# Two of sixteen base blocks moved behind the routed blocks of an expert phase

## The diff under test

The order of the blocks becomes 14 base blocks, 39 routed ones (N_0 = 14 to N_1 = 53) and the last two base blocks. The first two gathered tiles are both transposed in step 13, the others two steps ahead of their use as before. There are six buffers for the routed results instead of four; the block of zeros moves into a free part of `raw` to make room. GpSimd adds the base results in two pieces: 14 tiles where it added 16, and two tiles at the end. The load of the next phase's weights and bias, which overwrites the base weights, moves from the middle of the phase to its end, and the load of `goes` from tile 6 to tile 8.

```diff
--- before.py
+++ after.py
@@ -1223,10 +1223,25 @@
     NM = E_IN // P
     N_LUT, LW, N_PIECE = 16, 536, 8
     LK_OPS = 2 * N_LUT
+    N_0 = NT - 2
+    N_1 = N_0 + N_BLK
     N_ALL = NT + N_BLK
+    N_Y = 6
     base = 16
     n_s = 6
     W = N_EXP + n_s
+
+    def routed(n):
+        return N_0 <= n < N_1
+
+    def gathers(n):
+        if n == N_0 - 1:
+            return (0, 1)
+        return (n + 2 - N_0,) if 2 <= n + 2 - N_0 < N_BLK else ()
+
+    def tile_of(n):
+        return n if n < N_0 else n - N_BLK
+
     with Phase(core, tag) as ph:
         own = core.lend(f"{tag}_own", [P, NT, D], F32, 4 * KD * NT * P)
         wall = ph.sb("wall", [P, N_EXP * E_COLS])
@@ -1235,10 +1250,9 @@
         SU = ph.sb("SU", [P, 2, E_IN])
         H = ph.sb("H", [P, 2, E_IN])
         HT = ph.sb("HT", [P, 2, NM, P])
-        Yb = ph.sb("Yb", [P, 4, D])
+        Yb = ph.sb("Yb", [P, N_Y, D])
         ids = ph.sb("ids", [P, 2 * NT], I32)
         goes = ph.sb("goes", [P, N_BLK], I32)
-        zero = ph.sb("zero", [P, D])
         upper = ph.sb("upper", [P, P])
         ones = ph.sb("ones", [P, P])
         const = ph.sb("const", [P, 16 + 64 + N_BLK])
@@ -1265,6 +1279,7 @@
         free = base + E_COLS
         piece = [core.raw[:, free + i * LW:free + (i + 1) * LW] for i in range(2)]
         term = [core.raw[:, free + (2 + i) * LW:free + (3 + i) * LW] for i in range(3)]
+        zero = core.raw[:, free + 5 * LW:free + 5 * LW + D]
         UG = ph.ps("UG", [P, 2, 2, 512])
         TX = ph.ps("TX", [P, 512])
         TH = ph.ps("TH", [P, 512])
@@ -1300,7 +1315,7 @@
         ht_done = ph.sem("ht_done")
         y_ready = ph.sem("y_ready")
         y_done = ph.sem("y_done")
-        y_stored = [ph.kept_sem(f"y_stored{i}") for i in range(4)]
+        y_stored = [ph.kept_sem(f"y_stored{i}") for i in range(N_Y)]
         ids_in = ph.sem("ids_in")
         blank_in = ph.sem("blank_in")
         marked = ph.kept_sem("marked")
@@ -1348,7 +1363,7 @@
                 e.dma_start(const[:], core.arrays["l1_const"].partition_broadcast(P)).then_inc(const_in, 16)
                 e.wait_ge(zero_set, 1)
                 e.dma_start(gathered.rearrange("(b p) c -> p b c", p=P),
-                            zero[:].unsqueeze(1).broadcast_to([P, N_BLK, D])).then_inc(zeroed, 16)
+                            zero.unsqueeze(1).broadcast_to([P, N_BLK, D])).then_inc(zeroed, 16)
                 e.dma_start(lut[:], core.arrays[table].partition_broadcast(P)).then_inc(lut_in, 16)
                 for n in range(2):
                     load_piece(e, n)
@@ -1363,12 +1378,9 @@
                 for b in range(N_BLK):
                     need(e, tx_ready, b - 3)
                     e.dma_start(Xg[:, b % 4, :], gathered[b * P:(b + 1) * P, :]).then_inc(xg_in[b % 4], 16)
-                    if b == 6:
+                    if b == 8:
                         e.wait_ge(marked, 16 * 2 * NT)
                         e.dma_start(goes[:], owner.rearrange("(b p) o -> p (b o)", p=P), allow_slow_non_contiguous=True).then_inc(goes_in, 16)
-                        e.wait_ge(y_ready, NT)
-                        core.load_raw(e, next_raw)
-                        core.load_bias(e, next_bias)
                     if b in stores:
                         store_piece(e, stores[b])
                     if b - 1 in stores and stores[b - 1] + 2 < N_PIECE:
@@ -1376,10 +1388,13 @@
                 store_piece(e, N_PIECE - 1)
                 for i in range(2):
                     e.wait_ge(piece_out[i], 16 * (N_PIECE // 2))
+                e.wait_ge(y_ready, N_ALL)
+                core.load_raw(e, next_raw)
+                core.load_bias(e, next_bias)
 
             @block.gpsimd
             def _(e):
-                e.memset(zero[:], 0.0).then_inc(zero_set, 1)
+                e.memset(zero, 0.0).then_inc(zero_set, 1)
                 e.memset(ones[:], 1.0).then_inc(tri_set, 1)
                 e.wait_ge(tri_set, 1)
                 e.affine_select(out=upper[:], in_=ones[:], compare_op=ALU.is_gt, fill=0.0,
@@ -1397,30 +1412,32 @@
                         e.indirect_dma_start(out=owner, out_offset=bass.IndirectOffsetOnAxis(ap=slots[:, j, t:t + 1], axis=0),
                                              in_=ids[:, j * NT + t:j * NT + t + 1], in_offset=None).then_inc(marked, 16)
                 e.wait_ge(scattered, 16 * 2 * NT)
-                e.wait_ge(y_done, NT)
-                e.tensor_tensor(core.X[:], core.X[:], own[:], ALU.add).then_inc(own_added, 1)
+                e.wait_ge(y_done, N_0)
+                e.tensor_tensor(core.X[:, 0:N_0], core.X[:, 0:N_0], own[:, 0:N_0], ALU.add).then_inc(own_added, 1)
                 e.wait_ge(goes_in, 16)
                 for b in range(N_BLK):
-                    n = NT + b
+                    n = N_0 + b
                     e.wait_ge(y_done, n + 1)
                     e.indirect_dma_start(out=results, out_offset=bass.IndirectOffsetOnAxis(ap=goes[:, b:b + 1], axis=0),
-                                         in_=Yb[:, n % 4, :], in_offset=None).then_inc(y_stored[n % 4], 16)
-                for i in range(4):
-                    e.wait_ge(y_stored[i], 16 * len(range((i - NT) % 4, N_BLK, 4)))
-                e.wait_ge(own_added, 1)
+                                         in_=Yb[:, b % N_Y, :], in_offset=None).then_inc(y_stored[b % N_Y], 16)
+                e.wait_ge(y_done, N_ALL)
+                e.tensor_tensor(core.X[:, N_0:NT], core.X[:, N_0:NT], own[:, N_0:NT], ALU.add).then_inc(own_added, 1)
+                for i in range(N_Y):
+                    e.wait_ge(y_stored[i], 16 * len(range(i, N_BLK, N_Y)))
+                e.wait_ge(own_added, 2)
 
             @block.tensor
             def _(e):
                 def rhs(n, off, a, cols):
-                    return core.raw[:, base + a:base + a + cols] if n < NT else wall[:, bass.ds(off + a, cols)]
+                    return wall[:, bass.ds(off + a, cols)] if routed(n) else core.raw[:, base + a:base + a + cols]
 
                 def ups(n, off):
                     need(e, h_done, n - 1)
-                    if n >= NT:
-                        e.wait_ge(xt_done, n - NT + 1)
+                    if routed(n):
+                        e.wait_ge(xt_done, n - N_0 + 1)
                     for side, ready in enumerate((gate_ready, up_ready)):
                         for k in range(KD):
-                            x = XTf[:, k, n * P:(n + 1) * P] if n < NT else XTb[:, n % 2, k, :]
+                            x = XTb[:, n % 2, k, :] if routed(n) else XTf[:, k, tile_of(n) * P:(tile_of(n) + 1) * P]
                             mm = e.matmul(UG[:, n % 2, side, :], x, rhs(n, off, k * KI + side * E_IN, E_IN),
                                           start=(k == 0), stop=(k == KD - 1))
                         mm.then_inc(ready, 1)
@@ -1455,19 +1472,19 @@
                 mm.then_inc(lg_ready, 1)
                 offs = {}
                 for n in range(N_ALL + 2):
-                    if n == NT:
+                    if n == N_0:
                         e.wait_ge(w_at_done, 1)
                         e.wait_ge(wall_in, 16 * N_EXP)
                     if n < N_ALL:
-                        if n >= NT:
-                            offs[n] = e.value_load(w_at[0:1, n - NT:n - NT + 1], min_val=0, max_val=(N_EXP - 1) * E_COLS)
+                        if routed(n):
+                            offs[n] = e.value_load(w_at[0:1, n - N_0:n - N_0 + 1], min_val=0, max_val=(N_EXP - 1) * E_COLS)
                         ups(n, offs.get(n))
                     if 0 <= n - 1 < N_ALL:
                         hidden_t(n - 1)
                     if 0 <= n - 2:
                         downs(n - 2, offs.get(n - 2))
-                    if NT <= n + 2 < N_ALL:
-                        gathered_t(n + 2 - NT)
+                    for b in gathers(n):
+                        gathered_t(b)
                     if n == 2:
                         e.wait_ge(tri_set, 2)
                         e.wait_ge(chosen_done, 1)
@@ -1496,16 +1513,16 @@
                     if 0 <= n - 2:
                         m = n - 2
                         e.wait_ge(y_ready, m + 1)
-                        if m < NT:
-                            dst = own[:, m, :]
+                        if routed(m):
+                            r = m - N_0
+                            dst = Yb[:, r % N_Y, :]
+                            need(e, y_stored[r % N_Y], 16 * (r // N_Y))
                         else:
-                            dst = Yb[:, m % 4, :]
-                            need(e, y_stored[m % 4], 16 * ((m - NT) // 4))
+                            dst = own[:, tile_of(m), :]
                         e.activation(dst, Y[:, m % 2, 0:D], ACT.Copy).then_inc(y_done, 1)
-                    b = n + 2 - NT
-                    if 0 <= b < N_BLK:
+                    for b in gathers(n):
                         e.wait_ge(tx_ready, b + 1)
-                        need(e, up_ready, NT + b - 1)
```

(1 more changed line is left out.)

## The program it belongs to

```python
def _silu_mul(gu):
    d = gu.shape[-1] // 2
    return jax.nn.silu(gu[..., :d]) * gu[..., d:]
base_y = _silu_mul(x @ base_gate_up) @ base_down        # 256 -> 2 x 512 -> 256
xf = x.reshape(-1, h)
probs = jax.nn.softmax(xf @ gate_w, axis=-1)
w, idx = jax.lax.top_k(probs, K)                        # K = 2 of 8 experts
w = w / w.sum(axis=-1, keepdims=True)
comb = jnp.zeros((n, n_exp)).at[jnp.arange(n)[:, None], idx].add(w)
for e in range(n_exp):
    y = _silu_mul(xf @ expert_gate_up[e]) @ expert_down[e]
    out = out + comb[:, e:e + 1] * y
return out.reshape(b, s, h) + base_y
```

## The kernel as it stood

| what | value |
|---|---|
| time, median of 3 runs | 1922.14 us (1920.91 to 1925.55) |
| time of the profiled execution | 1930.46 us |
| its span | 1929.2 us |
| TensorE matmuls busy | 1678.8 us (87%) |
| VectorE busy | 1310.8 us (68%) |
| ScalarE busy | 911.9 us (47%) |
| GpSimd busy | 462.1 us (24%) |

### Profiler output for the unedited kernel

One profiled execution on the slowest core, in us unless ns is written; L12 is line 12 of the kernel. 1 busy time (PEld: TensorE's weight loads), 2 busy tenths in 40 slices (PEclk: granted clock), 3 DMA queues, 4 the chain that ended last, 5 costly groups with the idle time before them and its releaser, 6 DMA issues. The chain is left out here.

```text
span 1929.2 us, 29250 instructions
## 1 busy us (share of the span) xinstructions
PE 1678.8 (87%) x9846; PEld 1087.1 (56%) x9846; DVE 1310.8 (68%) x2461; ACT 911.9 (47%) x2005; POOL 462.1 (24%) x722
## 2 busy tenths in 40 slices
PE   6899999985988989999999188889879958868997
PEld 5344444444876866556666063344458736657886
DVE  4899999956656663665664558999764425655676
ACT  2478778764532432223333125777653346733221
POOL 1210000004040122762222523100041362441001
PEclk9799999997998998999999587999989978985999
DMA  6131111110000019331211233322100048831000
GB/s 202 51 100 39 33 38 37 34 66 20 1 3 7 1 55 389 79 64 58 67 58 43 93 109 98 101 60 60 62 27 1 1 56 88 89 36 64 12 15 20
DMA packets 141439, 117.66 MB, mean 61 GB/s; under 512 B 91034, under 2 KB 112554, under 8 KB 139372
## 3 DMA queue, kind: packets, MB, share of 16 engines
q1 hardware_dynamic: 129196, 92.15, 18.6%
q0 software_dynamic: 12096, 23.64, 5.1%
HBM read 74.44 MB, written 41.29 MB: 60 GB/s over the span
## 5 line engine op out<-in xcount | busy, mean ns | idle before, releaser
L628 DVE TENSOR_REDUCE l_MX_s<-l0a_SM 128x2 f32<-128x1024 f32 x256 | 303.8, 1221 | 20.7 <-PE l0a_SM L617 20.2
L694 ACT ACTIVATE l0a_PT<-l0a_ST 128x512 f32<-128x512 f32 x512 | 271.5, 602 | 92.2 <-PE l0a_ST L686 92.0
L694 ACT ACTIVATE l2a_PT<-l2a_ST 128x512 f32<-128x512 f32 x256 | 137.7, 599 | 60.5 <-PE l2a_ST L686 59.7
L628 DVE TENSOR_REDUCE l2x_MX_s<-l2a_SM 128x2 f32<-128x1024 f32 x128 | 150.7, 1220 | 16.3 <-PE l2a_SM L617 16.2
L686 PE MATMUL l0a_ST<-l_QA_s,l_KA_s 50*128 50x512 f32 x512 | 146.5, 434 | 0.6 <-ACT l0a_PT L694 0.6
L707 PE MATMUL l0a_PV<-l0a_PT,l_VA_s 128*32 128x512 f32 x1024 | 138.1, 611 | 3.0 <-ACT l0a_PT L694 0.4
L617 PE MATMUL l0a_SM<-l_KA_s,l_QA_s 48*128 48x512 f32 x512 | 135.8, 492 | 5.3 <-DVE l_MX_s L628 4.5
L1424 PE MATMUL l1e_UG<-l1e_wall_s,l1e_XTb_s 128*128 x312 | 140.3, 592 | 0.0
L1517 DVE TENSOR_TENSOR l1e_H_s<-l1e_SU_s,l1e_UG 128x512 f32<-128x512 f32 x55 | 37.8, 688 | 126.5 <-PE l1e_UG L1424 126.5
L686 PEld LDWEIGHTS l0a_ST<-l_QA_s,l_KA_s 50*128 50x128 f32 x512 | 70.4, 190 | 76.1 <-ACT l0a_PT L694 41.1
L617 PEld LDWEIGHTS l0a_SM<-l_KA_s,l_QA_s 48*128 48x128 f32 x512 | 53.2, 191 | 91.2 <-issue 54.0
(11 more groups left out here) (497 smaller groups left out, 4352.4 us busy)
## 6 DMA issues: line engine op xcount, KB each, us to landing
l1e_wall_s<-l_w SPq DMA_DIRECT2D x8, 1536.0 KB, 18.6
l_QA_s<-l_Qs SPq DMA_DIRECT2D x64, 96.0 KB, 2.3
l_KA_s<-l_Ks SPq DMA_DIRECT2D x128, 48.0 KB
l2x_QA_s<-l_Qs SPq DMA_DIRECT2D x192, 32.0 KB, 1.8
l_gathered<-l1e_zero_s SPq DMA_DIRECT2D x1, 4992.0 KB, 17.2
l1e_Xg_s<-l_gathered SPq DMA_DIRECT2D x39, 128.0 KB, 2.1
l1c_G_s<-l_results SPq DMA_DIRECT2D x16, 256.0 KB, 6.3
l2x_KA_s<-l_Ks SPq DMA_DIRECT2D x64, 64.0 KB, 1.9
```

What stands on the lines that cost most here:

```text
L628: e.tensor_reduce(to, SM[:, number["max", u, i] % 2], AXX, ALU.max).then_inc(mx_done, 1)
L694: e.activation(PT[:, (u * NS + s) % 4, a, :], ST[:, n % 3, :], ACT.Exp).then_inc(exp_done, 1)
```

## Timing with the edit

New time over old: 1.0037, so close to no change.

The changed kernel takes 1928.79 us (median of 7 runs, 1925.77 to 1929.74) against 1920.91 us for the kernel before (median of 7): a ratio of 1.0037, 95% interval 1.0019 to 1.0055. By the ratio that is about 7.1 us slower; the medians lie 7.9 us apart. On another occasion the same two kernels took 1922.95 us (12 runs) and 1916.85 us (23 runs): 1.0029, interval 1.0017 to 1.0040, about 5.6 us by the ratio and 6.1 us by the medians. So the change costs 6 to 8 us, 0.3 to 0.4%.

A forecast was written before the change was run, and what follows sets the result against it. The prediction took TensorE to set the pace through the expert blocks, waiting first for gathered tile 0. It summed +6.6 - 2.0 - 2.0 to about +2.6 us (0.14%), giving 1925 us, range 1918 to 1931.

The forecast's parts named there:

- one base block fewer ahead of tile 0: In front of the routed blocks: transpose wanted 5.60 us sooner, load not earlier, TensorE waits about 9.1 us; +5.6 us.
- one transpose less later: After the two transposes in one place, later work saves 0.2 us.
- The slow clock is paid once either way.: Behind the wait for tile 0: eight matmuls take 4.90 us, not 3.60, at clock 0.50, before and after the change.
- The second transpose: Beside the first, whose eviction it needs: 0.38 us eviction, 0.69 us slow transpose, a signal; about 1.2 us more.
- The addition: GpSimd's addition, cut to 14 of 16 tiles (7.8 us), should no longer make TensorE wait for H; -2.0 us.
- The end: Last result store (about 2.4 us) leaves the path, a two-tile addition (1.1 us) replaces it; saves 1 to 4, taken -2 us.
- the 10.46 us of idleness: GpSimd's idle time behind the last store; claimed to be mostly the end of the phase and to stay.
- The way to a faster kernel that was named: If the 10.46 us count from the store, hiding it returns 6 us or more; with tile 0 earlier too, 1915 us.
- The rival: From the run with 16 base blocks in front: late weights load, or six buffers with moved zeros, cost; ratio 1.000 to 1.003.

## Afterwards

### Why the prediction was right in its direction and short in its size

The prediction added up +2.6 us and gave 1925 us, with 1918 to 1931 as range. Measured were 1928.79 us and a cost of 6 to 8 us: inside the range, in the direction that was given, and more than twice as large. At 0.3 to 0.4% it lies on the edge between the two outcomes to which the prediction gave chances of 0.61 (within 0.3%) and 0.25 (slower by more).

The main cause is shown. In the changed order TensorE runs out of base work one block before it may start the routed ones, and the first gathered tile (tile 0) does not come sooner: TensorE waits 5.54 and 6.40 us for it in two traces, where the kernel before waits 0.24 us in one trace and 3.47 us in the other. With the tile's load issued some 12 us sooner in the changed order, the wait is gone and the kernel takes 1.0005 of the time before (0.9987 to 1.0023), not 1.0029 to 1.0037; with one base block put back in front the wait is 0.28 us and the ratio 1.0007 (0.9989 to 1.0025). The intervals touch those of the changed kernel (1.0017 to 1.0040 at the narrower one), so the times alone would not decide; the phase, from the issue of the lookup table's load to the first load of the combine phase, is 348.78 and 350.60 us in these two kernels, 356.58 and 358.08 in the changed one.

Term by term, with the second trace of each kernel, in which tile 0 landed 7.2 and 6.9 us after its issue; the phase differs by 6.20 us between them (350.38 and 356.58):

| term | predicted, us | measured, us |
|---|---|---|
| one base block fewer ahead of tile 0 | +5.6 | +5.60 |
| second transpose in the same place | +1.2 | +2.18 |
| tile 0 lands sooner, counted from the start of the phase | 0 | -0.37 |
| slow clock behind the wait | 0 | +2.01 (eight matmuls 5.61, not 3.60) |
| one transpose less later | -0.2 | -0.22 |
| TensorE's wait behind GpSimd's addition | -2.0 | -1.64 (1.42 of wait, and slower transposes behind it) |
| end of the phase | -2.0 | -1.36 (14.18 to 12.82) |
| sum | +2.6 | +6.20 |

- **The demand moved, the supply did not.** The prediction said that the transpose is wanted 5.6 us sooner while the load hangs on other things. Right: the load is issued at 810.1 to 810.7 us in the changed kernel and at 809.7 to 811.0 before.
- **"The slow clock is paid once either way."** This step failed, and it is the largest miss. The one trace at hand showed a wait of 3.47 us with a clock of 0.50 behind it, because its tile landed 9.8 us after the issue. In five other traces with this order of loads (of the kernel before, the changed kernel, and the changed kernel with 15 or 16 base blocks in front) it landed after 6.8 to 7.2 us. With such a landing the kernel before waits 0.24 us and its clock stays at 1.00; the changed kernel falls to 1.2 GHz and pays 2.0 us. That the long wait alone brings the clock down is not shown: with 15 base blocks in front and a wait of 0.28 us it fell too. For the same reason the wait came out at 5.5 to 6.4 us and not at 9.1, and the +2.35 us between the first traces understated the cost.
- **The second transpose** was priced with one eviction and came with two: TensorE also waits 0.53 us for the eviction of the second tile before its matmuls, and at the low clock each transpose takes 0.66 to 0.69 us. From the first transpose to the next up matmuls it is 2.45 us where it was 0.27.
- **The addition** held as argued, if for 1.64 us and not 2.0: cut to 14 tiles, it should no longer hold up TensorE. In the changed kernel it takes 7.76 us and meets the blocks so that TensorE does not wait for H at all in one trace, and 0.67 us in the other; before it was 1.42 and 2.02 us. The Trainium skill, "SBUF — State Buffer", section "Who interferes with whom", says that GpSimd and VectorE share a pair of SBUF ports under an exclusive lock, and that a VectorE instruction with two inputs in SBUF contends with a GpSimd instruction that reads SBUF. The trace agrees: a VectorE operation with two inputs in SBUF, 0.72 us elsewhere, took 9.64 us beside the addition of 8.87 us. In the trace without a wait, the operation that makes H ran in its usual 0.69 us while the addition was under way (it started at 842.59, the addition at 840.39); only the one behind it was held. So the cost depends on what VectorE has in front of the next H when the addition starts.
- **The end** gained 1.36 us, at the low side of the 1 to 4 us given. In all eight traces GpSimd starts the combine phase 9.0 to 9.2 us after the last thing it waits for, the landing of the last store or the end of its addition. So hiding the store gives back about its landing of 2.4 us, less the addition of 1.25 us in its place, and nothing of these 9 us; the greater part of the 10.46 us of idleness belongs to the end of the phase, as assumed. The way to a faster kernel that was named, 6 us from there, did not come.
- **The rival** that the late load of the next weights costs is not what slows this kernel, but it is real: with all 16 base blocks in front, the load beside the last stores makes the end 2.7 us longer (the last store lands after 5.0 us and not 2.4), and that kernel comes out at 1.0014 (0.9998 to 1.0030) although it never waits for tile 0.

What stays open: the timed runs have no trace, so it isn't shown how often the late landing happens. It was seen in one of two traces of the kernel before. It is also open which of the idle times around the two transposes brings the clock down.

### What to carry to other kernels

Before independent work is moved from in front of a dependent stage to behind it, see what that work was covering: here a transfer that landed just in time. The end gave back 1.4 us and the start cost 9.2. Price such a wait from more than one execution, since a landing that varies by 3 us turns a covered wait into an open one, and sooner issue of the load is the edit that goes to the cause.

### What the runs showed of the hardware

- Loads of 128 KB that run beside GpSimd's 32 small scatters (4 bytes for each of 128 partitions) land slowly. The four tiles issued from 797 to 798 us, ahead of the lookup's reload, took 6.4 to 8.0 us; those issued from 811 to 829 us, behind it, took 7.6 to 12.1 us in the first trace of the kernel before. The median of all 39 such loads is 2.1 us. That the scatters are what slows them was not tried.
- The clock did not follow the length of a single wait. After idle times of 0.62 and 0.80 us around the second transpose it stayed at 1.00 in two kernels (the next eight matmuls took 3.70 us); after 0.28, 0.56 and 0.79 us, with 15 base blocks in front, it fell to 0.50 and they took 5.39 us.
- The stretch from GpSimd's last completion in the phase to its first instruction of the next one took 9.0 to 9.2 us in all eight traces, whether it had waited for a store or for its own addition.
